# A two-layer graph network on one core: last-stage scatters split at steps 0, 4, 29 and 45

### Which function is being tuned?

```python
def _L0_gnn_ref(x, edge_indices, W_msg, b_msg, W_upd, b_upd):
    edge_in = jnp.concatenate([x[src], x[dst]], axis=-1)
    messages = edge_in @ W_msg + b_msg
    agg = jax.ops.segment_sum(messages, dst, num_segments=n)
    return jnp.concatenate([x, agg], axis=-1) @ W_upd + b_upd

def _L1_gnn_ref(x, edge_index, W, att_src, att_dst):
    ei = concatenate([edge_index, loops])       # self loops
    h = (x @ W.T).reshape(n, H, HD)
    alpha = leaky_relu(a_src[src] + a_dst[dst], 0.2)
    e = softmax of alpha over the edges of one dst
    msg = h[src] * (e[:, :, None] + 1.0)
    return segment_sum(msg, dst).reshape(n, -1)

x = _layernorm(x + _L0_gnn_ref(x, edge_index, ...))
x = _layernorm(x + _L1_gnn_ref(x, edge_index, ...))
# src (25000,) drawn evenly; dst = 100000 * uniform ** 2, sorted
```

### What was edited?

Early scatters of the last stage take 110 partitions from step 0, 112 from step 4, 120 from step 29 and 126 from step 45. Late rows are then 18 x 16 + 16 x 100 + 8 x 64 + 2 x 16 = 2432, which is 19 tiles of 128. The kernel runs `wait_for_dense` at the first step of each part, so four times and not twice, and stores the table of late indices in four parts. The tiles are loaded four at a time, in five loads and not six.

```diff
-EARLY_FROM = ((0, 110), (28, 120))
-LATE_N = 2688
+EARLY_FROM = ((0, 110), (4, 112), (29, 120), (45, 126))
+LATE_N = 2432
```

### Where does the old version spend its time?

The page is one execution under the profiler, slowest core; times in us unless marked ns, Lnnn a source line. Parts: engine busy times, 40 slices in busy tenths (PEclk is TensorE's granted clock), DMA queues, the critical chain, the costliest instruction groups (busy, mean ns, idle before and its releaser), DMA issues.

```text
span 1588.3 us, 24692 instructions
## 1 busy us (share of the span) xinstructions
PE 1139.9 (72%) x6615; PEld 896.2 (56%) x6666; DVE 958.9 (60%) x3619; ACT 814.2 (51%) x3392; POOL 796.3 (50%) x830
## 2 busy tenths in 40 slices
PE   1777888887787878861167777877777898878860
PEld 1767777777777777750055665655654454544430
DVE  5346666667777777840055565555578677766660
ACT  0334454454566666640055665665686566646650
POOL 4655555554666566347733323324302556565566
PEclk9989999999999999985578988888897989989975
DMA  2345555444666666641145555545464777767741
GB/s 63 88 119 143 139 153 145 139 137 125 204 195 205 197 210 204 188 145 27 24 120 152 165 152 154 163 151 163 142 198 149 232 228 233 235 201 223 220 132 50
DMA packets 191332, 250.64 MB, mean 158 GB/s; under 512 B 29424, under 2 KB 100087, under 8 KB 191195
## 3 DMA queue, kind: packets, MB, share of 16 engines
q1 hardware_dynamic: 163515, 209.96, 42.1%
q0 software_dynamic: 27680, 39.11, 10.7%
HBM read 144.16 MB, written 117.78 MB: 165 GB/s over the span
## 4 chain that ended last, share of the span: by engine, by line
PE 27%; DVE 21%; issue 18%; ACT 16%; another core or an unknown queue 15%; POOL 3%; DMA 0%; SPq 0%; DVEq 0%; ACTq 0%; POOLq 0%
PE bank L856 9%; ACT squares L1092 7%; PE bank L842 3%; ACT squares_e L1092 3%; DVE x_t L1411 3%; ACT rows L1246 2%; DVE delta L1572 2%; DVE out_st L1432 2%; ACT root_z L1107 2%; PE bank L864 2%; DVE rows L1445 2%; PE bank L881 2%; DVE bank L1500 2%; DVE s_z L1427 1%
## 5 line engine op out<-in xcount | busy, mean ns | idle before, releaser
L856 PE MATMUL bank<-w_yz,x_t 128*128 128x256 f32 x1568 | 448.3, 418 | 82.9 <-DVE x_t L1411 32.6
L1092 ACT ACTIVATE squares<-bank 128x256 bf16<-128x256 f32 (+1 forms) x784 | 291.6, 379 | 283.0 <-remote 144.0
L856 PEld LDWEIGHTS bank<-w_yz,x_t 128*128 128x128 f32 x1568 | 296.3, 210 | 151.1 <-issue 58.9
L748 POOL DMA_INDIRECT rows<-h_rows,q_i x196 | 196.1, 1001 | 289.2 <-DVE q_i L1514 198.6
L783 POOL DMA_INDIRECT out<-rows,dst_inner x196 | 197.3, 1007 | 142.1 <-ACT rows L1246 75.6
L705 POOL DMA_INDIRECT ring<-in_x,src_i x196 | 186.3, 950 | 147.1 <-PE bank L864 83.3
L705 POOL DMA_INDIRECT ring<-in_x,heads_all x196 | 188.9, 964 | 130.0 <-PE bank L864 83.2
L842 PE MATMUL bank<-ident,x_in 128*128 128x128 f32 (+1 forms) x784 | 127.6, 288 | 173.3 <-DVE x_t L1411 123.9
L1427 DVE RECIPROCAL s_z<-root_z 128x2 f32<-128x2 f32 x382 | 62.3, 163 | 314.0 <-issue 170.8
L842 PEld LDWEIGHTS bank<-ident,x_in 128*128 128x128 f32 (+1 forms) x784 | 96.2, 149 | 223.4 <-issue 219.5
L1432 DVE TENSOR_TENSOR out_st<-bank,s_z 128x256 f32<-128x256 f32 x382 | 162.2, 425 | 13.2
(11 more groups left out here) (310 smaller groups left out, 2207.4 us busy)
## 6 DMA issues: line engine op xcount, KB each, us to landing
x_in<-in_x SPq DMA_DIRECT2D x195, 256.0 KB
out<-out_st SPq DMA_DIRECT2D x195, 256.0 KB
src_rows<-delta SPq DMA_DIRECT2D x49, 264.0 KB
rows<-src_rows SPq DMA_DIRECT2D x49, 264.0 KB
h_rows<-delta SPq DMA_DIRECT2D x49, 264.0 KB
node_rows<-node SPq DMA_DIRECT2D x49, 256.0 KB
ring<-node_rows SPq DMA_DIRECT2D x49, 256.0 KB
sum_rows<-rows SPq DMA_DIRECT2D x49, 256.0 KB
```

The costliest lines, as they stand in the source:

```text
L748: pool.indirect_dma_start(rows[:, t, :], None, h_rows.rearrange("p (t c) -> (p t) c", c=HA), bass.IndirectOffsetOnAxis(ap=q_i[:, t:t + 1], ...
L856: pe.matmul(bank[0:parts, b, j * 256:j * 256 + 256], x_t[:, k % 2, r:r + parts], w_yz[:, :], start=j == 0, stop=True, skip_group_check=True)
L1092: return nc.scalar.activation(squares_to, in_, ACT.Square, scale=float(D) ** -0.5, accum_out=out1)
```

### How long did it take before?

| | |
|---|---|
| time, median of 3 runs | 1226.92 us (1226.14 to 1227.93) |
| span of the profiled execution | 1588.3 us |
| PE / DVE / ACT / POOL busy in the span | 72% / 60% / 51% / 50% |
| early scatters (L783) | 196, 197.3 us busy, mean 1007 ns |
| late tiles (L792) | 21 |
| TensorE clock over the span | 0.893 |

### What did the forecast say?

GpSimd's own pace from step 44's first scatter was taken to set the end: 2.57 us less for two late tiles, about 0.7 more for waits, net 1.9 less, giving 1225.1 us, range 1223.3 to 1227.4 us.

### Faster or slower?

Run time stayed within half a per cent, up by 0.39%.

The change takes 1233.3 us (median of 6, 1230.22 to 1234.28) beside 1227.58 us of before (median of 6, 1226.14 to 1228.30). The medians are 5.7 us apart. The ratio is 1.0039, with a 95% interval of 1.0027 to 1.0050: by it the change is 4.8 us slower, where 1.9 us less was forecast.

A forecast was written before the change was run, and what follows sets the result against it.

The forecast's parts named there:

- the sum: GpSimd's run from step 44 to the last scatter: 2.57 us less and about 0.7 more, net 1.9 us less, 0.15%.
- the part that looked free: Early scatters with more partitions: 120 keep GpSimd 1.00 us and 128 keep it 0.98 us, so no cost.
- two late tiles: Taken out of GpSimd's closing run of 21 late tiles, 1.287 us apart: 2.57 us less.
- the two new waits: Waits on dense stores: nothing at step 4; at step 45, 0.21 us plus a 0.30 us gap, 0.5 to 0.9 with register load.
- a register load: At the step 45 wait, in GpSimd's closed run: brings the wait's cost to an estimated 0.5 to 0.9 us.
- The feared way to a slower end: Steps 4 and 45: waits reached before stores land, two 2.3 us stalls, 1229 us; slower by over 0.2% had chance 0.10.
- a scatter that waited 4.24 us for ScalarE's rows: Opens step 44, at 1527.52 us of the trace; from there GpSimd's own pace was said to set the end.

The follow-up runs named there:

- its two parts: The change without its part of 112 partitions, 1232.36 us, and the change without its part of 126 partitions, 1233.09 us.

### Why was the prediction wrong?

The forecast was 1225.1 us, 1.9 us less than before; the change took 1233.3 us, 4.8 us more by the ratio of 1.0039.

**The main cause is a term that the sum didn't have: the drain of GpSimd that closes the program.** The sum ended at the last scatter. Behind it the drain takes 7.92 us after the change and 2.20 us before, 5.7 us more, with every packet landed by then. What makes it long is how many descriptors the last stage has sent, where a descriptor is one entry of a DMA (a row, or 4 bytes). For each of the 16 DMA engines a scatter of 110 partitions sends 11, one of 112 only 8, one of 120 or 128 sends 9, one of 126 sends 10. The change has 100 scatters of 112 partitions, most of which had 110 before, and its count ends at 1901, where before had 2195. Between 2042 and 2060 the drain falls from about 9 us to 1 us. The kernel before with 15 late tiles left out (2060) took 1206.71 us, and with 17 left out (2042) 1211.92 us: two tiles less cost 5.2 us, with drains of 0.97 and 8.98 us. The part of 112 partitions is what the long drain needs: with it but without 126 partitions the drain was 8.00 us, and without it but with 126 partitions and 19 tiles 2.04 us. So the part that looked free, more partitions in the early scatters, which the forecast priced by GpSimd's time for a scatter alone, moved the kernel to the wrong side of that jump.

**What the drain's length measures.** On both sides of the jump it is 0.076 us and 81.6 ns for each indirect DMA that the stage has sent since a certain point. In the kernels with long drains the point is the hole of 4.2 to 6.0 us in which GpSimd issues nothing: 96 DMAs come behind it in the change (7.92 us) and 109 in the kernel with 17 tiles left out (8.98 us). In those with short drains it is a later point, as if there had been a second such clearing: 26 DMAs in the kernel before (2.20 us). That later point is worked out from the drains; no record marks it. On this reading the change stays short of the second clearing, so its drain has 96 DMAs to deal with and not 24.

**Right: two late tiles are worth about 2.6 us.** Left out of the kernel before by themselves, they gave a ratio of 0.9982, 2.2 us less with an interval of 1.0 to 3.4 us; 0.16 us of it is a shorter drain. From the first late tile to the last scatter GpSimd takes 27.00 us before and 24.45 us in the change. That gain is in the change and is lost again in the drain.

**Right at step 4, too high at step 45: the two new waits.** They were put at nothing at step 4 and at 0.5 to 0.9 us at step 45; what is above 0.5 us, for a register load, had no row behind it. Alone they gave 1227.26 us beside 1227.49 us of before. At step 4 the first scatter comes 1.46 us after its rows with the wait and 1.47 us without; at step 45 the wait widens a gap of 0.30 us to 0.42 us. The feared way to a slower end, GpSimd stalled at these waits because the stores had not landed, did not occur; its 2.3 us for a stall had no row behind it. Such a stall came only in a kernel that moved the wait for 120 partitions to step 24, and was 6.79 us long. So the end came out slower by another path than the one that the forecast named.

**Missed: GpSimd is behind at step 44.** The forecast began at a scatter that waited 4.24 us for ScalarE's rows, in a trace that was 29% longer than the timed runs. In a trace of 1224.5 us GpSimd starts step 44 of the kernel before 1.64 us after the rows are ready, and in the change 3.39 us after. From there on GpSimd does not catch up, so this lag goes into the end. Both carry what is left of a hole in which GpSimd issues nothing: 4.34 us at step 23 before, 5.50 us at step 30 in the change. In the traces of all ten kernels, and in the long one too, the hole stands where the count of descriptors from the stage's first scatter would pass 1024, after 1017 to 1023. Scatters of 112 partitions fill the count later, which leaves fewer steps to catch up. That is 1.75 us more in this pair of traces. In the others the spread is wide: 3.40 and 3.84 us in the two kernels that send spare DMAs ahead of the stage, 2.54 us in the change without 126 partitions, and 1.39 to 1.93 us in those with the scatters of before. No run moved the hole inside the change, so that its place costs this much is argued, not shown.

**The sum by what was measured.** 2.57 us less for the tiles, 5.72 more for the drain, 1.75 more for the hole and 0.1 for the wait give 5.0 us more; the interval of the ratio is 3.3 to 6.1 us. The two traces themselves are 7.6 us apart (1232.1 and 1224.5 us). What this sum leaves is mainly that ScalarE's rows of step 44 come 3.31 us later in the trace of the change; 1.65 us of it are there at step 0 already. Against it, the change takes 0.57 us less between the first scatter of step 44 and the first late tile. The rows of step 44 are ready at 1162.55 to 1163.90 us in the kernels with the scatters of before, at 1165.72 to 1166.18 us in the change and its two parts, and at 1162.23 and 1163.32 us in the change with spare DMAs. Whether the change itself delays them, and so has a further cost ahead of the scatters, is not shown.

**What stays open.** The thresholds are seen as 1017 to 1023 and as 2042 to 2060; that they are 1024 and 2048 is the reading that fits. That the change crosses back when its own count is raised was tried only with spare DMAs sent ahead of the stage, and those did not count: the drain stayed at 7.91 us. The Trainium skill, in DMA: Bandwidth & Descriptors, section SWDGE vs HWDGE vs iDMA, says that for a DMA issued from GpSimd its software builds the descriptors and appends them to rings in SBUF, and SBUF — State Buffer, section SBUF size: 192, 224, or 256?, sets 16 KiB of each partition aside for them. At 16 bytes each, as the first page's section Terms has it, a partition would hold 1024, an estimate from these pages; that GpSimd gives back used places in the hole and in the drain would fit it, but no run here shows a ring. Nor is it settled why the second passing, during the late tiles of the kernel before, leaves no hole (their gaps are 0.30 to 0.31 us), nor what leaves out the DMAs that were sent ahead of the stage: GpSimd was idle for 21.55 us between the spare scatters and the stage, and that was not varied. The 590 gathers ahead of the stage, 9 descriptors each for an engine, show no such hole either: near the places where their count would pass a multiple of 1024 the longest gap is 1.9 us. Whether the change would gain with some 150 descriptors more inside its stage was not tried.

### What carries over to other kernels?

Where a closed run of GpSimd's indirect DMAs sets the end, the program ends after its drain, not after its last scatter: subtract the start of the last scatter from the span before and after, here 5.0 us and 10.7 us. Count the descriptors that each form of scatter sends, since the number of partitions changes them by jumps (11 for 110 partitions, 8 for 112), and price a change that lowers a count as carefully as one that raises it. Count also how many indirect DMAs come behind the last hole: here they cost 82 ns each in the closing drain. A forecast that begins at a wait in a trace far longer than the timed runs should first ask whether that wait exists in them.

### What did the runs show of the hardware that was not expected?

- GpSimd's closing drain takes 0.97 to 8.98 us with nothing in flight. It grows by 81.6 ns for each indirect DMA of the stage behind a hole (7.92 us for 96 DMAs, 8.98 us for 109), and the kernels with 2060 descriptors or more for each engine have only 0.97 to 2.20 us.
- GpSimd takes 0.94 us for a scatter of 112 partitions, less than the 0.99 us for 110; the scatter of 110 sends 48 packets and that of 112 sends 32.
- GpSimd has one hole of 4.2 to 6.0 us without a wait in the last stage, at the same scatter in every kernel with the same step scatters up to there: the 94th indirect DMA of the stage in those that start as before, the 122nd in those with 112 partitions from step 4.
